# A selective scan on four engines: a third of the states' products added in pairs on GpSimd, helpers placed anew, the loop written out

## The chip, the cores and the metric

The kernel runs on one core of one Trainium2 chip. The metric is the device time of one execution in microseconds; runs of the same kernel are compared by their median. TensorE, VectorE, ScalarE, GpSimd and SyncE each run their own instruction stream and are tied by semaphores.

## What is computed

A vision tower of two layers on 64 images of 256 tokens with 192 channels, all in float32, each of its four parts followed by a residual and a layer norm:

```python
h = _L0_tok_ref(x, curve, proj_w, proj_b)             # tokens picked from the image
h = _layernorm(h + _L0_attn_ref(h, ...))              # Mamba block, 384 channels x 32 states
h = _layernorm(h + _L0_ffn_ref(h, L0_ffn_weight))
h = _layernorm(h + _L1_attn_ref(h, ...))              # a block with 16 states
h = _layernorm(h + _L1_ffn_ref(h, ...))               # 8 experts, two chosen per token, one shared
```

Nearly all that matters here is the scan of the Mamba block:

```python
dA  = jnp.exp(delta[..., None] * A)
dBx = (delta * xc)[..., None] * Bm[:, :, None, :]
def step(h, inp):
    dA_t, dBx_t, C_t = inp
    h = dA_t * h + dBx_t
    y = jnp.einsum('bdn,bn->bd', h, C_t)              # sum over the 32 states
    return (h, y)
...
y = jnp.moveaxis(ys, 0, 1) + xc * D
```

## The kernel before

A unit is two images, 512 tokens; there are 32 units. A unit's scan has 96 sub-steps: 32 states (n) times 3 chunks (c) of 128 channels, sub-step a = 3n + c. Sub-steps are taken in blocks of two (NG = 2), so block b holds a = 2b and 2b + 1. For each sub-step:

- ScalarE makes the decay of a, 128x512 (line 927, three sub-steps ahead), and for each state the input scaled by B, token-major, in sT (line 938).
- TensorE turns sT to channel-major in PSUM, four 128x128 transposes into D[a % 2] (`fill`, line 676, one sub-step ahead). It waits for the scan of a - 2.
- VectorE scans: h = decay * h + D along the 512 tokens (`scan`, line 1227), into a ring of four blocks (NX = 4). The first scan of a block waits until TensorE has read the block four before.
- GpSimd multiplies a block of two by the row of C, spread over all partitions (`weigh`, line 1376, 128x1024), in place.
- TensorE adds the product, transposed, to y[c] in PSUM: four 128x128 transposes that accumulate (`add_up`, line 691, four sub-steps behind). y thus sums over the states. At state 0 it first adds xc times D (line 685).
- SyncE spreads two rows of C per six sub-steps to c_rep (`replicate`, line 399).

Everything else of the tower (embedding, projections, convolutions, router, experts, norms) is cut into small helpers that run between the sub-steps of the scan. The table AT gives each helper on each engine a due step: "mul5": 193 on TensorE means that it runs in the slot two units later at sub-step 193 - 192 = 1; a negative number means that it runs in the slot of the unit before, a number from 96 to 191 in that of the unit after. Within a sub-step the order is fixed: TensorE does fill(j + 1), the helpers due at j, then add_up(j - 4); GpSimd does the product of block (j - 2)/2, then helpers; VectorE the scan of j, then helpers; SyncE the next row pair of C, then helpers. BANK says which of the three PSUM banks T0 to T2 a helper uses; a later helper waits until the bank's last user is done. The helpers named below: embed, x0T, xz, zt, taps0, gate0, BC, delta, soft, duT prepare the next unit's scan; actT, outproj, x1T, ffn, xnT, w_in, taps1, xd, dt, states, w_out, x3T, gate, route, cwT finish the layers of the unit before; up, mul and down are the experts (mul of expert e on GpSimd multiplies by the routing weight's row in crep, which holds one expert at a time and is filled by crep e on SyncE); rstd, norm, prenorm and bias are the norms' parts on GpSimd; res4 and norm4 end a unit.

The slots of the units run one after the other in `run_units`: from -1 to 3 and from 30 to 33 written out, and 4 to 29 in a loop of 13 turns with two units each, where the numbers to wait for are computed in registers.

Of the kernel before, what the change touches and what calls it, by code (L numbers as in the profile page):

```python
# [28 lines left out]
NG = 2  # L29
# [4 lines left out]
SUM_BEHIND, TAIL_BEHIND = 4, 5  # L34
NH = 5
# [9 lines left out]
def columns(widths):  # L45

    at, start = {}, 0
    for name, w in widths:
# [64 lines left out]
PLAN = {e: [[(name, a // SUBS) for name, a in at.items() if a % SUBS == j] for j in range(SUBS)] for e, at in AT.items()}  # L113


class Unit:

# [10 lines left out]
def build(nc, pixels, curve, p128, p96, fold, out, units=UNITS):  # L128
    ctx = ExitStack()
    with ctx:  # L130
# [192 lines left out]
        def run_units(eng, body):  # L323
# [8 lines left out]
            for n in range(min(units, 4)):  # L332
                one(n, n % 2)
# [1140 lines left out]
```

## Time and profile before

| | us |
|---|---|
| median of 3 runs | 6980.59 |
| lowest and highest | 6967.11, 6990.21 |
| profiled execution | 6987.1 |
| its span, first to last instruction | 6985.1 |

| engine | busy us | share of the span |
|---|---|---|
| TensorE (matmul) | 6221.1 | 89% |
| VectorE | 5909.3 | 85% |
| ScalarE | 5549.4 | 79% |
| GpSimd | 5013.7 | 72% |

Times are of one profiled execution. PE is TensorE's matmul, PEld its weight load (the two overlap), DVE VectorE, ACT ScalarE, POOL GpSimd, SP SyncE, a q behind a name its queue. The ends of matmuls are modelled, so their busy time is more than what they hold the engine for. L691 is line 691 of the kernel. "x<-y,z" is output and inputs. A bracket at the end of a row is the idle time ahead of it and what ended that. A sub-step's number is that of its scan on VectorE, counted from the unit's first scan. The mean granted clock of TensorE is 0.963 of full speed.

### The profile page before, as it was taken

Reading aid. Unit: us, or ns where it says so; the run is one execution under the profiler, and the core shown is the slowest. Engines: PE = TensorE matmul, PEld = TensorE weight load, DVE = VectorE, ACT = ScalarE, POOL = GpSimd, SP = SyncE. Lnnn points to the kernel's source line nnn. Section 1 sums busy time; section 2 is a strip of 40 time slices with the busy share of each in tenths; the row PEclk is TensorE's granted clock in tenths of the full one; section 3 lists DMA queues with packets and bytes.
Section 4 is the critical chain, followed back from the end, with each engine's and each line's share of the span. In section 5 each row is a group of like instructions: output and inputs, shape, how many; then the busy total and the mean of one; then the engine's idle time right before and its main releaser. Section 6 shows DMA issues by size and latency. Waiting matters only on the chain.

```text
span 6985.1 us, 121043 instructions
## 1 busy us (share of the span) xinstructions
PE 6221.1 (89%) x37468; PEld 4758.8 (68%) x37468; DVE 5909.3 (85%) x7927; ACT 5549.4 (79%) x9861; POOL 5013.7 (72%) x2790
## 2 busy tenths in 40 slices
PE   5899999988899988899989999889999889999986
PEld 3676677766677766677666777666777666777664
DVE  4888988888888888888888888889888888888883
ACT  4888888878888878888788888788888778888871
POOL 3777777767687767687777777677777676877772
PEclk8999999999999999999999999999999999999997
DMA  2111111111111111111111111111111111111110
GB/s 63 49 50 54 47 53 53 60 50 55 44 60 53 58 52 52 47 57 56 54 51 50 49 57 57 52 55 47 54 53 60 51 52 47 57 56 57 53 51 20
DMA packets 131441, 366.10 MB, mean 52 GB/s; under 512 B 14017, under 2 KB 30817, under 8 KB 130529
## 3 DMA queue, kind: packets, MB, share of 16 engines
q1 hardware_dynamic: 130656, 357.47, 15.8%
q8 instruction: 341, 5.59, 0.3%
q14 instruction: 348, 2.84, 0.1%
q0 software_dynamic: 96, 0.20, 0.0%
HBM read 342.22 MB, written 15.40 MB: 51 GB/s over the span
## 4 chain that ended last, share of the span: by engine, by line
PE 37%; issue 22%; DVE 18%; POOL 14%; ACT 5%; DMA 3%; DVEq 0%; POOLq 0%; SPq 0%; ACTq 0%
PE D L676 9%; PE y L691 9%; POOL h L1376 9%; DVE h L1227 6%; PE T L561 5%; PE T L444 4%; POOL hid L1346 3%; PE T L599 2%; DVE T L1041 2%; PE T L549 2%; DVE T L1180 2%; POOL delta L1352 2%; ACT sT L938 1%; DMA crep<-cw_dram 1%; ACT decay L927 1%
## 5 line engine op out<-in xcount | busy, mean ns | idle before, releaser
L1376 POOL TENSOR_TENSOR h<-h,c_rep 128x1024 f32<-128x1024 f32 x1536 | 3662.9, 2395 | 1522.5 <-DVE h L1227 1478.3
L1227 DVE TENSOR_TENSOR_SCAN h<-decay,D 128x512 f32<-128x512 f32 x3072 | 3628.8, 1209 | 620.5 <-PE D L676 542.4
L927 ACT ACTIVATE decay<-delta,w 128x510 f32<-128x510 f32 x3072 | 2192.5, 714 | 484.4 <-DVE h L1227 476.7
L938 ACT ACTIVATE sT<-duT,Bt 128x384 f32<-128x384 f32 x4096 | 2374.4, 604 | 52.5 <-PE D L676 52.1
L676 PE MATMUL D<-w,sT 128*128 128x128 f32 x12288 | 1914.5, 279 | 310.8 <-DVE h L1227 190.9
L691 PE MATMUL y<-w,h 128*128 128x128 f32 x12288 | 1906.3, 278 | 21.2 <-POOL h L1376 21.2
L691 PEld LDWEIGHTS y<-w,h 128*128 128x128 f32 x12288 | 1493.8, 144 | 567.6 <-issue 492.4
L676 PEld LDWEIGHTS D<-w,sT 128*128 128x128 f32 x12288 | 1456.7, 144 | 391.1 <-DVE h L1227 223.8
L561 PE MATMUL T<-xeT,w 96*128 96x512 f32 x2304 | 1093.6, 600 | 1.4 <-DVE hid L1163 0.8
L561 PEld LDWEIGHTS T<-xeT,w 96*128 96x128 f32 x2304 | 402.8, 193 | 311.9 <-issue 308.2
L1180 DVE SCALAR_TENSOR_TENSOR T<-convin,w,T 128x512 f32<-128x512 f32 x576 | 430.0, 746 | 15.5 <-ACT T L842 5.1
L549 PE MATMUL T<-w,hid 128*128 128x192 f32 x2304 | 412.6, 330 | 25.0 <-POOL hid L1346 21.4
L549 PEld LDWEIGHTS T<-w,hid 128*128 128x128 f32 x2304 | 373.1, 191 | 35.8 <-POOL hid L1346 20.6
L1346 POOL TENSOR_TENSOR hid<-hid,crep 128x512 f32<-128x512 f32 x256 | 326.3, 1275 | 94.8 <-DMA crep<-cw_dram 82.8
L824 ACT ACTIVATE hid<-T 128x512 f32<-128x512 f32 x288 | 169.2, 587 | 241.2 <-PE T L561 178.0
L629 PE MATMUL T<-xc,w 128*128 128x512 f32 x576 | 274.4, 604 | 19.9 <-DVE hid L1157 18.2
L1163 DVE TENSOR_TENSOR hid<-hid,T 128x512 f32<-128x512 f32 x288 | 194.0, 674 | 85.7 <-PE T L561 84.3
L599 PE MATMUL T<-w,S 96*128 96x384 f32 x512 | 246.1, 628 | 5.2 <-DVE gz L1197 3.5
L1157 DVE SCALAR_TENSOR_TENSOR hid<-hid,T 128x512 f32<-128x512 f32 x288 | 192.6, 669 | 64.6 <-ACT hid L824 62.5
L1041 DVE SCALAR_TENSOR_TENSOR T<-small,w,T 128x512 f32<-128x512 f32 x288 | 215.4, 748 | 12.1 <-ACT T L770 5.3
L588 PE MATMUL T<-S,w 96*128 96x512 f32 x384 | 186.4, 608 | 33.6 <-DVE gz L1197 33.6
L483 PE MATMUL T<-xT,w 96*128 96x512 f32 x384 | 186.1, 607 | 23.2 <-DVE act L1048 22.3
(174 smaller groups left out, 6464.1 us busy)
## 6 DMA issues: line engine op xcount, KB each, us to landing
c_rep<-c_dram SPq DMA_DIRECT2D x512, 512.0 KB, 3.7
crep<-cw_dram SPq DMA_DIRECT2D x256, 256.0 KB, 3.6
result<-xe SPq DMA_DIRECT2D x32, 384.0 KB, 2.8
w<-in_p SPq DMA_DIRECT2D x1, 2745.0 KB, 22.5
w<-in_p SPq DMA_DIRECT2D x1, 2711.5 KB, 10.4
c_dram<-rows SPq DMA_DIRECT2D x32, 64.0 KB, 3.0
tokc<-tok_dram SPq DMA_DIRECT2D x64, 3.0 KB
h<-in_fold SPq DMA_DIRECT2D x1, 672.0 KB, 23.7
```

Of the source, the lines that this page charges most:

```text
L549: last = mm(two(bank)[:, k % 2, :], hid[:, e % NH, tok(k)], w2[:, e, :], start=(e == ROUNDS[r][0]), stop=(e == ROUNDS[r][-1]))
L561: last = mm(T[bank][:, :], w[:, c, e * INTER:(e + 1) * INTER], xeT[:, c, :], start=(c == 0), stop=(c == KM - 1))
L599: last = mm(T[bank][:, 0:DI], x0T[:, c, tok(k)], win[:, c, DI:], start=(c == 0), stop=(c == KM - 1))
L676: last = nc.tensor.transpose(D[a % ND][:, tok(k)], sT[:, n % NS, k, c * 128:(c + 1) * 128], ident)
L691: last = mm(y[c][:, tok(k)], h[:, b % NX, s, tok(k)], ident, start=False, stop=(n == DS - 1 and k == TILES - 1), is_transpose=True, skip_g ...
L927: f(halves(decay[:, a % NA, :])[:, :, 1:], halves(delta[:, U.parity, c, :])[:, :, 1:], ACT.Exp, scale=a_neg[:, c, n:n + 1]).then_inc(decay ...
L938: last = f(sT[:, n % NS, k, :], duT[:, U.parity, k, :], ACT.Copy, scale=Bt[:, U.parity, k, n:n + 1])
L1041: v.scalar_tensor_tensor(halves(T[bank][:, :]), convin1[:, m, :, t:t + L], cw1[:, m, t:t + 1], halves(T[bank][:, :]), ALU.mult, ALU.add).t ...
L1180: v.scalar_tensor_tensor(halves(T[bank][:, :]), convin0[:, :, t:t + L], cw0[:, m, t:t + 1], halves(T[bank][:, :]), ALU.mult, ALU.add).then ...
L1227: v.tensor_tensor_scan(h[:, b % NX, s, :], decay[:, a % NA, :], D[a % ND][:, :], 0.0, ALU.mult, ALU.add).then_inc(scanned.sem, 1)
L1346: g_.tensor_tensor(hid[:, e % NH, :], hid[:, e % NH, :], crep[:, :], ALU.mult).then_inc(expert_scaled.sem, 1)
L1376: g_.tensor_tensor(h[:, b % NX], h[:, b % NX], row, ALU.mult).then_inc(weighted.sem, 1)
```

## The change

It has three parts. First, PRE = (0,): of chunk 0, the products of states 0 and 1, of 2 and 3, and so on are added on GpSimd, in h, right after the block that holds the second of them, and TensorE transposes only the sum. `first_of_pair` is true for a = 0, 6, 12, ..., `second_of_pair` for a = 3, 9, 15, ...; `sums` and `joins` count how many of TensorE's sums and of GpSimd's adds lie before a. TensorE skips the first of a pair and waits for the add (a new semaphore, paired) at the second. VectorE, ahead of the first scan of a block, waits also for the add that reads a buffer of the block four before. Second, AT and BANK are replaced: nearly every helper stands at another step. Third, `run_units` writes out all 35 slots (-1 to 33) and has no loop; tests for a unit number in a register go.

```diff
+PRE = (0,)
@@ the table AT, cut to GpSimd's part
-    "POOL": {"rstd0": 108, "norm1": 109, "mul5": 215, "rstd1": 121, "prenorm": 123, "rstd_pre": -66, "mul6": 223,
-           "norm0": -64, "mul7": 224, "norm2": 136, "rstd4": 234, "bias": 141, "norm4": 244, "rstd3": 150,
-           "norm3": 152, "mul0": 168, "soft0": -23, "mul1": 170, "soft1": -20, "mul2": 175, "mul3": 179,
-           "mul4": 180, "soft2": -12},
+    "POOL": {"rstd0": 115, "norm1": 115, "rstd1": 125, "prenorm": 126, "mul5": 225, "mul6": 227, "rstd_pre": -61,
+           "mul7": 230, "norm0": -57, "norm2": 148, "bias": 148, "rstd4": 246, "norm4": 247, "rstd3": 158,
+           "norm3": 158, "mul0": 174, "soft0": -18, "mul1": 174, "soft1": -17, "mul2": 177, "mul3": 178,
+           "mul4": 182, "soft2": -9},
...
+def first_of_pair(a):
+
+    return a % CI in PRE and a // CI % 2 == 0
+
+
+def second_of_pair(a):
+
+    return a % CI in PRE and a // CI % 2 == 1
...
+def sums(a):
+
+    return a - count(first_of_pair, a)
+
+
+def joins(a):
+
+    return count(second_of_pair, a)
@@ run_units
-            one(-1, 1)
-            for n in range(min(units, 4)):
-                one(n, n % 2)
-            if units > 6:
-                with eng.Fori(2, units // 2 - 1) as j:
-                    one(j * 2, 0)
-                    one(j * 2 + 1, 1)
-            for n in range(max(4, units - 2), units + 2):
+            for n in range(-1, units + 2):
                 one(n, n % 2)
@@ add_up, TensorE
-                if s == 0:
+                if first_of_pair(a):
+                    return
+                if second_of_pair(a):
+                    pe.wait_ge(*paired.of(U, joins(a + 1)))
+                elif s == 0 or first_of_pair(a - 1):
                     pe.wait_ge(*weighted.of(U, b + 1))
@@ scan, VectorE
-                    dve.wait_ge(*summed.of(U, NG * (b + 1 - NX)))
+                    dve.wait_ge(*summed.of(U, sums(NG * (b + 1 - NX))))
+                    for k in range(NG * (b - NX), NG * (b + 1 - NX)):
+                        if first_of_pair(k):
+                            dve.wait_ge(*paired.of(U, joins(k + CI + 1)))
@@ weigh, GpSimd
+                for s in range(NG):
+                    a = NG * b + s
+                    if second_of_pair(a):
+                        mine, other = h[:, b % NX, s, :], h[:, (a - CI) // NG % NX, (a - CI) % NG, :]
+                        pool.wait_ge(*weighted.of(U, b + 1))
+                        g_.tensor_tensor(mine, mine, other, ALU.add).then_inc(paired.sem, 1)
```

Of the rest of AT, the steps that the prediction speaks of, as sub-steps of the slot in which they run, before and after: on TensorE up5 83 and 10, outproj1 10 and 16, embed1 26 and 22, mul6 14 and 28, up8 30 and 34, duT1 89 and 87, duT2 91 and 89; on VectorE soft 71 and 78, mul1 73 and 78, mul2 75 and 81, up2 75 and 81, up3 76 and 82, mul8 35 and 43, res410 40 and 46; on SyncE crep1 71 and 78, crep2 73 and 78, crep3 75 and 78.

## Rows read from the trace of the kernel before

**Rows 1.** The page, busy time and share of the span of each engine.

```profile
PE 6221.1 (89%) x37468; PEld 4758.8 (68%) x37468; DVE 5909.3 (85%) x7927; ACT 5549.4 (79%) x9861; POOL 5013.7 (72%) x2790
```

**Rows 2.** The page, chain that ended last, shares by engine.

```profile
PE 37%; issue 22%; DVE 18%; POOL 14%; ACT 5%; DMA 3%; DVEq 0%; POOLq 0%; SPq 0%; ACTq 0%
```

**Rows 3.** Waits: engine and waiting work <- releaser: us in total, times, longest us.

```profile
DVE h L1227 <- PE D L676: 542.4, 616, 15.7
POOL h L1376 <- DVE h L1227: 1478.3, 624, 10.3
PE D L676 <- DVE h L1227: 190.9, 83, 4.1
```

**Rows 4.** Windows, unit 13's slot cut at its sub-steps 42 and 78; busy us by engine.

```profile
core 0: us, PE busy (x) PEld busy (x) DVE busy (x) ACT busy (x) POOL busy (x), PEclk, DMA share, GB/s
2802.60:2880.10 77.50, 76.75 (x511) 61.92 (x509) 70.52 (x101) 69.70 (x128) 66.69 (x39) 1.00 0.17 55
2880.10:2982.70 102.60, 85.76 (x455) 60.19 (x455) 90.67 (x127) 77.78 (x136) 60.92 (x33) 0.95 0.13 39
2982.70:3015.40 32.70, 31.13 (x220) 26.66 (x218) 23.50 (x23) 26.58 (x48) 31.06 (x17) 1.00 0.29 90
```

**Rows 5.** Windows, the same slot, sub-steps 12 to 35, then 72 to 95.

```profile
2825.50:2866.50 41.00, 40.46 (x256) 30.90 (x254) 37.79 (x58) 36.72 (x66) 39.69 (x28) 1.00 0.20 65
2970.00:3015.40 45.40, 43.83 (x280) 34.62 (x278) 33.64 (x35) 36.02 (x64) 43.68 (x24) 1.00 0.26 79
```

**Rows 6.** Line 1203, once per unit: min/median/max ns, first and last start; three stretches.

```profile
L1203 DVE SCALAR_TENSOR_TENSOR S<-S x3: 1733/1734/1734, 439.0 to 856.8; 128x1536 f32<-128x1536 f32 x3
...
L1203 DVE SCALAR_TENSOR_TENSOR S<-S x26: 1731/1733/1734, 1067.1 to 6356.0; 128x1536 f32<-128x1536 f32 x26
...
L1203 DVE SCALAR_TENSOR_TENSOR S<-S x2: 1732/1733/1734, 6356.0 to 6563.7; 128x1536 f32<-128x1536 f32 x2
```

**Rows 7.** Timeline of TensorE's weight loads where the loop jumps back.

```profile
1749.21 0.52 PEld L691 LDWEIGHTS y<-w,h 128*128 128x128 f32 x4
1750.99 0.42 PEld L676 LDWEIGHTS D<-w,sT 128*128 128x128 f32 x4 [1.25 <-issue]
```

**Rows 8.** Timeline of TensorE's weight loads, transposes back to back.

```profile
3006.91 0.47 PEld L640 LDWEIGHTS T<-w,S 128*128 128x128 f32 x4
3007.34 0.47 PEld L691 LDWEIGHTS y<-w,h 128*128 128x128 f32 x4
3007.78 0.47 PEld L676 LDWEIGHTS D<-w,sT 128*128 128x128 f32 x4
```

**Rows 9.** Timeline of GpSimd: a helper's operations, then five products in a row.

```profile
2997.53 1.27 POOL L1346 TENSOR_TENSOR hid<-hid,crep 128x512 f32<-128x512 f32 x1 [1.17 <-DMA crep<-cw_dram]
2998.76 1.28 POOL L1352 TENSOR_TENSOR delta<-delta,S 128x512 f32<-128x512 f32 x1
3000.12 1.27 POOL L1355 TENSOR_TENSOR S<-delta,xc 128x512 f32<-128x512 f32 x1
3001.34 11.68 POOL L1376 TENSOR_TENSOR h<-h,c_rep 128x1024 f32<-128x1024 f32 x5
```

**Rows 10.** Groups by line: the scan, an expert's product on VectorE and GpSimd, norm2's two.

```profile
L1227 DVE TENSOR_TENSOR_SCAN h<-decay,D 128x512 f32<-128x512 f32 x3072 | 3628.8, 1209 | 620.5 <-PE D L676 542.4 <-PE y L691 25.2 <-DVE gt_ L1118 5.7
L1163 DVE TENSOR_TENSOR hid<-hid,T 128x512 f32<-128x512 f32 x288 | 194.0, 674 | 85.7 <-PE T L561 84.3
L1346 POOL TENSOR_TENSOR hid<-hid,crep 128x512 f32<-128x512 f32 x256 | 326.3, 1275 | 94.8 <-DMA crep<-cw_dram 82.8 <-DVE hid L1163 11.9
L1335 POOL TENSOR_TENSOR xs<-xs,rstd 128x768 f32<-128x768 f32 x32 | 46.9, 1467 | 2.5
L1333 POOL TENSOR_TENSOR rstd<-rstd,w 128x4 f32<-128x4 f32 x32 | 32.1, 1003 | 0.0
```

**Rows 11.** Single lines of VectorE, all operands in SBUF: min/median/max ns.

```profile
L1114 DVE TENSOR_TENSOR gt_<-gt_,w x32: 192/2381/2389, 416.4 to 6915.2; 128x32 f32<-128x32 f32 x32
L1116 DVE TENSOR_TENSOR gt_<-gt_ x32: 174/176/176, 418.8 to 6915.4; 128x16 f32<-128x16 f32 x32
```

More of the change, by code:

```diff
@@ L68, with count @@
 AT = {
[35 rows of a table removed]
-}
-BANK = {"actT0": 2, "actT1": 1, "actT2": 2, "outproj0": 0, "outproj1": 2, "x1T0": 0, "x1T1": 0, "ffn0": 1,
[7 rows of a table removed]
-PLAN = {e: [[(name, a // SUBS) for name, a in at.items() if a % SUBS == j] for j in range(SUBS)] for e, at in AT.items()}
[35 rows of a table added]
+}
+BANK = {"actT0": 0, "actT1": 2, "actT2": 0, "outproj0": 0, "outproj1": 2, "x1T0": 1, "x1T1": 1, "ffn0": 0,
[7 rows of a table added]
+PLAN = {e: [[(name, a // SUBS) for name, a in at.items() if a % SUBS == j] for j in range(SUBS)] for e, at in AT.items()}
+def first_of_pair(a):
+    return a % CI in PRE and a // CI % 2 == 0
+def second_of_pair(a):
+    return a % CI in PRE and a // CI % 2 == 1
+def count(which, a):
+    per_unit = sum(which(k) for k in range(SUBS))
+    return sum(which(k) for k in range(a % SUBS)) + a // SUBS * per_unit
+def sums(a):
+    return a - count(first_of_pair, a)
+def joins(a):
+    return count(second_of_pair, a)
 class Unit:
@@ L120, in __init__ @@
         self.n, self.parity = n, parity
-        self.has_previous = not isinstance(n, int) or n > 0
+        self.has_previous = n > 0
     def nth(self, per_unit, k):
@@ L276, in build @@
         weighted = Signal("weighted", BLOCKS)
-        summed = Signal("summed", SUBS)
+        paired = Signal("paired", joins(SUBS))
+        summed = Signal("summed", sums(SUBS))
         diag_in = Signal("diag_in", CI)
@@ L326, in role @@
                 def role(behind):
-                    there = not isinstance(n, int) or 0 <= n - behind < units
+                    there = 0 <= n - behind < units
                     return Unit(n - behind, (parity + behind) % 2) if there else None
                 body(role)
-            one(-1, 1)
-            for n in range(min(units, 4)):
-                one(n, n % 2)
-            if units > 6:
-                with eng.Fori(2, units // 2 - 1) as j:
-                    one(j * 2, 0)
-                    one(j * 2 + 1, 1)
-            for n in range(max(4, units - 2), units + 2):
+            for n in range(-1, units + 2):
                 one(n, n % 2)
@@ L867, in step @@
                     act.wait_ge(*embed_pe.of(W, i + 1))
-                    if not isinstance(W.n, int) or W.n > 1:
+                    if W.n > 1:
                         act.wait_ge(*res_dve.of(W, 2 - 2 * res_dve.per_unit))
@@ L901, in step @@
                 def step(W):
-                    if not isinstance(W.n, int) or W.n > 1:
+                    if W.n > 1:
                         act.wait_ge(*scaled.of(W, -DS))
@@ L984, in tail @@
             def tail(V, c):
-                dve.wait_ge(*summed.of(V, SUBS - CI + c + 1))
+                dve.wait_ge(*summed.of(V, sums(SUBS - CI + c + 1)))
                 part = gz[:, V.parity, :, c * 128:(c + 1) * 128]
@@ L1193, in step @@
                 def step(W):
-                    if k == 0 and (not isinstance(W.n, int) or W.n > 1):
+                    if k == 0 and (W.n > 1):
                         dve.wait_ge(*act_tp.of(W, -CI))
```

76 rows, old and new, of tables (AT, BANK) are left out of this document.

## The prediction, made before the changed kernel ran

> **What bounds the kernel now.** I read the busy shares first [rows 1]: TensorE 89%, VectorE 85%, ScalarE 79%, GpSimd 72%. No engine is idle for long, so the time is that of four engines tied together, not that of one. The chain that ended last goes the same way: 37% TensorE's work, 22% issue, 18% VectorE, 14% GpSimd [rows 2]. The waits [rows 3] show how they are tied: the scan waited 542.4 us for the transposes into D (17 us per unit), these waited 190.9 us for scans, and GpSimd's product waited 1478.3 us for scans. So GpSimd has room somewhere, and the question is where.
>
> The windows answer that. One unit's slot is 212.8 us, cut into three [rows 4]. A, sub-steps 0 to 41, 77.5 us: TensorE is busy 76.75, VectorE 70.52, GpSimd 66.69. B, sub-steps 42 to 77, 102.6 us: VectorE 90.67, TensorE 85.76, GpSimd only 60.92. C, sub-steps 78 to 95, 32.7 us: TensorE 31.13, GpSimd 31.06, VectorE 23.5. In A and C TensorE's busy time fills the clock, in B VectorE's does. The finer cut [rows 5] shows GpSimd just as full as TensorE in sub-steps 12 to 35 (39.69 of 41.0 us, 97%) and 72 to 95 (43.68 of 45.4 us, 96%). Room on GpSimd is in B (42 us) and in sub-steps 0 to 11.
>
> **The change part by part.** 1. TensorE's transposes. With PRE = (0,) the steps a = 0, 6, 12, ... of a unit are no longer summed on TensorE; each is added on GpSimd to step a + 3. Sixteen of 96 groups of four transposes go. Back to back such groups start 0.43 to 0.44 us apart [rows 8]; that is the real price, since the busy time per instruction is modelled. Saved: 16 x 0.44 = 7.0 us per unit. Evenly spread, 7 of the pairs lie in A, 3 in C, 6 in B. Where TensorE is full (A, C, and 72 to 77) eleven of them count: 4.8 us per unit, 153 us in 32 units. The six of B lie beside VectorE, and are worth at most their 2.6 us. The new plan puts a helper of TensorE into nearly every sub-step whose sum is gone (those with remainder 4 by 6: up5 at 10, outproj1 at 16, embed1 at 22, mul6 at 28, up8 at 34, ...), which is how that time could be used.
>
> 2. GpSimd's adds. Each is 128x512 with both inputs in SBUF. The trace has no such add; the nearest rows are products of that shape, 1275 ns [rows 10], and the one that waits for its predecessor starts 0.08 us after it [rows 9]. The bound below is the product's rate in a row, 11.68 us for five of double size, half of 2.34, 1.17 us [rows 9]; the bound above is 1.28 plus 0.08. I take 1.35, since the add too waits for the product it follows. 16 x 1.35 = 21.6 us per unit, 691 us in all; GpSimd goes from 5013.7 to some 5705 us, 82% of the old span. On this engine the add costs three times what the four transposes cost on TensorE. An add on VectorE would be 0.67 us as its own product of that size [rows 10], but VectorE has no room in B. The Trainium skill (GPSIMD Reference, section 4.1, Engine selection) sends an elementwise add of a tile to VectorE and calls GpSimd about two times slower for two inputs; the rows agree with 1275 against 674 ns, and by that rule the change would put 10.8 us on VectorE instead of 21.6 on GpSimd.
>
> 3. Side work placed anew. What counts is what crosses the borders of A, B and C. On GpSimd mul0, mul1, soft0 and soft1 go from B to C (two of 1.28 and two pairs of 2.55, 7.6 us), and norm2 from A to B (1.47 + 1.00 = 2.5 us [rows 10]). GpSimd in A and C together: 97.75 busy now, plus ten adds 13.5, plus 7.6, less 2.5 = 116.4 us. Norm0 stands at 39 and its 2.9 us can run into B: 113.5. Both are above the 110.2 us that A and C take now, so there GpSimd becomes the bound. At the 96 to 97% that it reaches where it is full it would be 117 us; without idle time 113.5. I take the middle, near 115: +4.6 us. In B VectorE loses soft (1.73 [rows 6]) and mul1, mul2, up2, up3 (0.67 each), and gains mul8 and res410 (at most 0.67 each): -3.1 us. To this comes up to 2.6 us of part 1; I take half, so B is -4.4 us. Sum of 1 to 3: +0.2 us per unit, 6 us in all: nothing. From both sides: -4.8 (GpSimd hides everything, and TensorE's eleven groups are won) to +6.4 (rival R2).
>
> 4. New waits. TensorE waits for the add at the sum of a + 3, and the next fill of D stands behind it, which the scan needs. A product and an add behind scan 6m+3 take 2.36 + 1.35 us, then sum and fill 0.6 each: 4.9 us, while the scans ahead of 6m+9 take 5 x 1.21 = 6.05 us. VectorE's scan 6m+8 waits for the same add, since h has four buffers: 3.7 us against 4 x 1.21 = 4.8. So at full pace both fit with about 1.1 us left, as long as GpSimd isn't behind; when it is, its own load (part 3) sets the time. Queued behind that scan is all of VectorE's side work. In C GpSimd has mul0, soft0, mul1 at sub-step 78 and soft1 at 79; crep holds one row, so mul1 waits for a DMA issued after mul0, now 1.17 us with a product between [rows 9]; soft0 covers it likewise. SyncE holds crep1 to crep3 at 78 ahead of the next c_rep, which is needed only at GpSimd's sub-step 86. Nothing for these.
>
> 5. Units written out. The slots in the loop are those of units 4 to 29. The once-per-unit instruction of line 1203 starts at 1067.1 and 25 units later at 6356.0: 211.56 us each [rows 6]. In the written-out slots it is (856.8 - 439.0)/2 = 208.9 and 6563.7 - 6356.0 = 207.7, on average 208.5. The difference, 3.06 us in 26 units, is 79.5 us. Part of it is seen where the loop jumps back: TensorE stands 1.25 us for nothing but issue [rows 7]. The bound below is that alone, 13 x 1.25 = 16 us; the bound above is the whole against the shortest slot, 26 x 3.9 = 101 us. I take 79.5, as like work is compared in it. The Trainium skill (Runtime: NRT & Kernel Launch, section Instruction fetch mechanics) says that a taken branch breaks the sequential prefetch of instructions; the 1.25 us agree.
>
> **The sum.** The profiled execution: 6987.1 us, of which 6985.1 are its span. Less 79.5, plus 6: 6914. The median of the runs before, 6980.6, is 6.5 us lower than that execution, so 6907, and I say 6905 us, 1.1% less.
>
> **The rivals.** R1, TensorE's relief counts in full. For it: the scan's 542.4 us behind the transposes, and helpers laid into the freed sub-steps. Against it: GpSimd's 97% in the same stretches. -4.8 us x 32 = -153: 6905 - 153 = 6752 us.
>
> R2, GpSimd takes TensorE's place in A and C and keeps half of its present idle time there. It has 12.4 us now; 6.2 kept gives 113.5 + 6.2 = 119.7, that is +9.5, less 3.1 for B: +6.4 us x 32 = +205, so 7110 us, slower. Place: sub-steps 78 to 95 and 12 to 41, where product, add and side work queue and the scans wait for h. For it: 1478.3 us of waits of GpSimd for scans, one at a time, that no plan has removed yet. Against it: it ran at 97% in places. It decides from +2.5 us per unit on, which is the loop's gain per unit.
>
> R3, the written-out units aren't faster: the shorter slots at both ends were due to less work beside them. Slots 2 and 3 have all roles, which speaks against it. 6905 + 79.5 = 6985 us, no change.
>
> R4, GpSimd holds VectorE off. Line 1114, 32 elements from SBUF, takes 2381 ns in the median and 192 at least, while line 1116 beside it takes 176 [rows 11]: it stands for the rest of a product of 2.36 us, though the scan (one input in PSUM) keeps its 1209 ns. Six such places cost some 10.7 us per unit (2.2 at line 1114); if these grow with GpSimd's share, 72 to 82%, it is +1.5 us x 32 = +48: 6953 us. The Trainium skill (GPSIMD Engine Reference, section 1, Specifications) has the two engines share their SBUF interfaces, with contention from VectorE's instructions with two SBUF inputs.
>
> **How the numbers follow.** Forecast 0.42, R1 0.19, R2 0.25, R3 0.06, R4 0.08. A measurement of this kernel tells about 0.3%, 21 us, from no change, so the bounds are 6960 and 7001. Faster: 0.33 + 0.19 + 0.01 + 0.03 = 0.56. Same: 0.05 + 0.02 + 0.03 + 0.03 = 0.13. Slower: 0.04 + 0.23 + 0.02 + 0.02 = 0.31, in the order forecast, R1, R2, R3, R4. The forecast's own range by its bounds is 6860 to 6985. The wide range goes toward both main rivals and leaves out about 0.1 on each side: 6770 to 7060.
>
> **What would show it.** TensorE's groups of line 691 fall from 12288 to 10240, 512 adds of about 1.3 us appear on GpSimd, and its busy time is near 5700 us. Slots of line 1203 are near 209 us all through and no longer differ between the ends and the middle (R3: they do). In A and C GpSimd is at 98% and more (forecast) or at 93% with scans and transposes waiting for it (R2); in R1 the wait of the scan for D falls well below 542 us and GpSimd's waits for scans stay above 500 us. What would make the prediction wrong: an add far from 1.3 us, GpSimd idle in C, a granted clock in B below its 0.95 (it is 1.00 in A and C [rows 4]; TensorE has less to do beside VectorE there), or a helper now late that stops TensorE (duT1 and duT2 follow soft1 and soft2 by eight and two sub-steps, thirteen and seven before).

## The result, and the profile after

| | before | after |
|---|---|---|
| median, us | 6975.05 | 6648.28 |
| lowest and highest | 6967.11, 6990.21 | 6646.73, 6649.02 |
| ratio, 95% interval | | 0.9529 (0.9511 to 0.9547) |
| span of the profiled execution | 6985.1 | 6644.9 |

The change makes the kernel 4.7% faster, 327 us; 1.1% were forecast, and the time lies below the range. The page of the kernel after has the busy time of the engines (answers to [rows 1]) and the chain that ended last ([rows 2]):

```profile
PE 6008.9 (90%) x35420; PEld 4477.9 (67%) x35420; DVE 5661.8 (85%) x7927; ACT 5529.3 (83%) x9861; POOL 5594.2 (84%) x3302
...
POOL 36%; PE 22%; ACT 17%; DVE 16%; issue 7%; DMA 1%; DVEq 0%; POOLq 0%; SPq 0%; ACTq 0%
```

GpSimd rose from 72 to 84%, TensorE lost 212 us, as expected. What was not expected is VectorE: 247.5 us less busy, with the same 7927 instructions. GpSimd now leads the chain (36%, it was 14%), and issue fell from 22% to 7%. The groups by line (answer to [rows 10]; line 1410 is the new add, 1404 the product, 716 TensorE's sum, 1255 the scan):

```profile
L1404 POOL TENSOR_TENSOR h<-h,c_rep 128x1024 f32<-128x1024 f32 x1536 | 3609.7, 2367 | 682.9 <-DVE h L1255 682.8
L1255 DVE TENSOR_TENSOR_SCAN h<-decay,D 128x512 f32<-128x512 f32 x3072 | 3625.0, 1208 | 570.7 <-PE D L697 552.7 <-POOL h L1410 1.8 <-ACT decay L952 0.4
L716 PE MATMUL y<-w,h 128*128 128x128 f32 x10240 | 1592.6, 279 | 83.2 <-POOL h L1404 75.5 <-POOL h L1410 1.0
L1410 POOL TENSOR_TENSOR h<-h 128x512 f32<-128x512 f32 x512 | 655.1, 1279 | 40.2
```

The 512 adds take 1279 ns each (1.35 us with its wait was taken), the transposed sums are 10240. GpSimd's idle time ahead of its product fell from 1522.5 to 682.9 us. The waits, answer to [rows 3]:

```profile
DVE h L1255 <- PE D L697: 552.7, 653, 15.7
PEld y L716 <- POOL h L1404: 189.1, 258, 3.7
PEld D L697 <- ACT sT L963: 176.6, 300, 6.3
```

The scan waits as long for its transposes as before (552.7 for 542.4 us). Unit 13's slot cut at sub-steps 42 and 78, as in [rows 4]:

```profile
2684.65:2760.90 76.25, 72.32 (x467) 56.56 (x466) 69.72 (x98) 69.16 (x125) 75.00 (x46) 1.00 0.17 57
2760.90:2847.40 86.50, 76.86 (x429) 55.61 (x428) 79.20 (x126) 72.04 (x131) 64.25 (x38) 0.96 0.14 45
2847.40:2884.80 37.40, 36.31 (x216) 26.66 (x214) 27.92 (x26) 31.47 (x55) 35.31 (x22) 1.00 0.25 78
```

A and C together take 113.65 us (110.2 before, near 115 forecast), with GpSimd at 97% there. B takes 86.5 us where 98.2 were forecast and 102.6 stood before. So nearly all of the miss is in B, 11.7 us in this slot, where VectorE's busy time fell by 11.5 us instead of 3.1. (A part of the loop's gain, which the forecast counts apart, lies in B too, and this slot was longer than the mean before. Over the whole kernel the miss is 6905 - 6648 = 257 us, 8.0 us per unit.)

Line 1228 after is line 1203 before (answer to [rows 6]):

```profile
L1228 DVE SCALAR_TENSOR_TENSOR S<-S x3: 2350/2673/2677, 452.4 to 852.0; 128x1536 f32<-128x1536 f32 x3
...
L1228 DVE SCALAR_TENSOR_TENSOR S<-S x27: 1757/2671/2718, 1051.6 to 6246.1; 128x1536 f32<-128x1536 f32 x27
```

A slot is (6246.1 - 1051.6)/26 = 199.8 us in the middle and (852.0 - 452.4)/2 = 199.8 at the beginning. The single lines of VectorE, answers to [rows 11] (1114 before is 1139 after, 1116 is 1141), and the scan over the 16 states, 1099, that was line 1074 before:

```profile
L1139 DVE TENSOR_TENSOR gt_<-gt_,w x32: 191/193/194, 429.1 to 6570.7; 128x32 f32<-128x32 f32 x32
L1141 DVE TENSOR_TENSOR gt_<-gt_ x32: 174/174/177, 429.4 to 6570.9; 128x16 f32<-128x16 f32 x32
L1099 DVE TENSOR_TENSOR_SCAN small<-small x32: 681/682/683, 381.7 to 6541.7; 64x256 f32<-64x256 f32 x32
```

Line 1139 takes 193 ns in the median; its twin took 2381. In the kernel before, VectorE stood in such operations behind GpSimd: the profile counts them as busy from their start, but they do not end before GpSimd's product does. Such an operation is called held below, and the time that it takes beyond its own is the hold. The six places of the prediction cost 10.7 us per unit. In the kernel after, three other places cost 3.0 us: line 1228 above (2671 ns, where its twin took 1733), and these two:

```profile
L1081 DVE SCALAR_TENSOR_TENSOR small<-small x32: 416/1380/1387, 375.9 to 6538.5; 64x256 f32<-64x256 f32 x32
L1150 DVE TENSOR_TENSOR gt_<-gt_ x32: 184/1330/1352, 439.7 to 6575.6; 128x32 f32<-128x32 f32 x32
```

The difference, 7.7 us per unit, is VectorE's 247.5 us.

### The profile page after: what moved, and what is told of

Its sections match the earlier page's. It is cut to its first block, busy times and chain, and to the rows that moved or that the text cites. A ratio compares the mean times of both kernels' runs of the same rounds, so it can differ in the third digit from the quotient of the medians.

```text
span 6644.9 us, 101406 instructions
## 1 busy us (share of the span) xinstructions
PE 6008.9 (90%) x35420; PEld 4477.9 (67%) x35420; DVE 5661.8 (85%) x7927; ACT 5529.3 (83%) x9861; POOL 5594.2 (84%) x3302
## 4 chain that ended last, share of the span: by engine, by line
POOL 36%; PE 22%; ACT 17%; DVE 16%; issue 7%; DMA 1%; DVEq 0%; POOLq 0%; SPq 0%; ACTq 0%
POOL h L1404 23%; DVE h L1255 8%; ACT sT L963 5%; ACT decay L952 4%; PE D L697 4%; POOL h L1410 4%; PE y L716 3%; PE T L582 3%; POOL hid L1374 2%; PE T L609 2%; DVE T L1205 2%; PE T L504 2%; POOL delta L1380 2%; PE T L650 1%; PE T L620 1%
## 5 line engine op out<-in xcount | busy, mean ns | idle before, releaser
L1404 POOL TENSOR_TENSOR h<-h,c_rep 128x1024 f32<-128x1024 f32 x1536 | 3609.7, 2367 | 682.9 <-DVE h L1255 682.8
L1255 DVE TENSOR_TENSOR_SCAN h<-decay,D 128x512 f32<-128x512 f32 x3072 | 3625.0, 1208 | 570.7 <-PE D L697 552.7
L697 PEld LDWEIGHTS D<-w,sT 128*128 128x128 f32 x12288 | 1436.8, 143 | 489.0 <-ACT sT L963 176.6
L716 PE MATMUL y<-w,h 128*128 128x128 f32 x10240 | 1592.6, 279 | 83.2 <-POOL h L1404 75.5
L716 PEld LDWEIGHTS y<-w,h 128*128 128x128 f32 x10240 | 1224.9, 143 | 542.4 <-issue 328.6
L1410 POOL TENSOR_TENSOR h<-h 128x512 f32<-128x512 f32 x512 | 655.1, 1279 | 40.2
L609 PE MATMUL T<-S,w 96*128 96x512 f32 x384 | 233.5, 741 | 111.3 <-ACT S L855 111.3
L1380 POOL TENSOR_TENSOR delta<-delta,S 128x512 f32<-128x512 f32 x96 | 122.7, 1278 | 103.6 <-DVE S L1228 103.6
```

The source lines that it names most:

```text
L609: last = mm(T[bank][:, :], win[:, c, m * 128:(m + 1) * 128], x0T[:, c, :], start=(c == 0), stop=(c == KM - 1))
L697: last = nc.tensor.transpose(D[a % ND][:, tok(k)], sT[:, n % NS, k, c * 128:(c + 1) * 128], ident)
L716: last = mm(y[c][:, tok(k)], h[:, b % NX, s, tok(k)], ident, start=False, stop=(n == DS - 1 and k == TILES - 1), is_transpose=True, skip_g ...
L1255: v.tensor_tensor_scan(h[:, b % NX, s, :], decay[:, a % NA, :], D[a % ND][:, :], 0.0, ALU.mult, ALU.add).then_inc(scanned.sem, 1)
L1404: g_.tensor_tensor(h[:, b % NX], h[:, b % NX], row, ALU.mult).then_inc(weighted.sem, 1)
L1410: g_.tensor_tensor(mine, mine, other, ALU.add).then_inc(paired.sem, 1)
```

## The experiments

Ratios are against the kernel before on the same chip. "Slot" is the mean of the slots of units 4 to 29, from the starts of the scans in each trace; it was 211.5 us before. "Plan" is the placement of the helpers, that is the tables AT and BANK: the old plan is that of the kernel before, the new one that of the kernel after.

**Taking the change apart.** e1 is the kernel before, written out:

```diff
-            one(-1, 1)
...
-            for n in range(max(4, units - 2), units + 2):
+            for n in range(-1, units + 2):
                 one(n, n % 2)
```

> The kernel before with run_units written out and nothing else. Both theories below agree: the loop's slots fall from 211.56 us to the 208.5 us of the written-out ones, 26 x 3.06 = 80 us less than before, so about 6895 us (ratio 0.989). If the shorter slots at both ends were due to less work beside them: 6975 us, ratio 1.00.

6921.16 us, ratio 0.991 (0.9893 to 0.9927), 62.6 us less than before. The slot is 209.0 us. The loop's price is real and a little less than forecast (79.5).

e2 is the kernel after with the loop put back:

```diff
-            for n in range(-1, units + 2):
-                one(n, n % 2)
+            one(-1, 1)
+            for n in range(min(units, 4)):
+                one(n, n % 2)
+            if units > 6:
+                with eng.Fori(2, units // 2 - 1) as j:
+                    one(j * 2, 0)
+                    one(j * 2 + 1, 1)
+            for n in range(max(4, units - 2), units + 2):
+                one(n, n % 2)
```

> The changed kernel (pairs, new plan) with the loop of the kernel before put back. If the loop's price is the jump and the registers, it is the same as before, 80 us: 6728 us, ratio 0.965. If it depends on how full TensorE is, less: the new plan has TensorE's lightest stretch at the end of a slot (7.1 us of transposes and helpers in 8.1), so the jump might be hidden: 6680 us.

6751.4 us, 0.9663 (0.9647 to 0.9679): the loop costs 103 us here, more than in the old plan, though the jump falls into TensorE's lightest stretch. Both expectations were low. In the mean slot the first six sub-steps take 11.67 instead of 9.44 us and the last six 9.32 instead of 8.10. A part of this is TensorE's clock, whose two levels are 1.2 and 2.4 GHz. Around the jump ahead of unit 14 TensorE stands 3.70 and 1.77 us for nothing but issue (line 704 is the fill, 723 the sum):

```profile
2923.85 0.71 PEld L704 LDWEIGHTS D<-w,sT 128*128 128x128 f32 x4 [3.70 <-issue]
...
2926.76 0.29 PEld L723 LDWEIGHTS y<-w,h 128*128 128x128 f32 x2 [1.77 <-issue]
```

The first six sub-steps of unit 14 in e2, and then in the kernel after:

```profile
2922.99:2937.55 14.56, 12.22 (x71) 11.55 (x72) 9.26 (x10) 8.32 (x15) 7.85 (x4) 0.67 0.13 39
2884.81:2894.26 9.45, 9.01 (x72) 8.19 (x71) 9.04 (x12) 8.60 (x16) 9.32 (x5) 1.00 0.21 67
```

The granted clock is 0.67 instead of 1.00, so for two thirds of these 14.56 us TensorE ran at the lower level. In the kernel before, with the loop too, it is 1.00 there.

e3 is the kernel after without pairs, e4 the kernel after with the old plan:

```diff
-PRE = (0,)
+PRE = ()
```

> The changed kernel with PRE = (): new plan, written out, every product transposed on TensorE, no adds on GpSimd. Theory H (the gain beyond the loop is that VectorE's operations with two SBUF inputs no longer stand behind a product of GpSimd, 7.9 us per unit, which is a matter of the plan alone; the pairs are worth nothing): 6650 us, within 40. Theory P (the gain beyond the loop is TensorE's relief): it is lost here, 6895 us.

```diff
-    "SP": {"crep5": 192, "img": -95, "crep6": 225, "crep7": 229, "store": 245, "cw": 170, "crep0": 171,
+    "SP": {"img": -82, "crep6": 223, "crep7": 224, "store": 242, "cw": 159, "crep0": 167, "crep1": 167,
...
-BANK = {"actT0": 0, "actT1": 2, "actT2": 0, "outproj0": 0, "outproj1": 2, "x1T0": 1, "x1T1": 1, "ffn0": 0,
+BANK = {"actT0": 2, "actT1": 1, "actT2": 2, "outproj0": 0, "outproj1": 2, "x1T0": 0, "x1T1": 0, "ffn0": 1,
...
```

> The changed kernel with AT and BANK of the kernel before: pairs and written out, old plan. Theory H: VectorE's operations are held as before, so about 6895 us, plus what GpSimd's adds cost where it was full (up to 200 us more). Theory P: TensorE's relief comes here too, 6895 less 150 to 250, so 6650 to 6750 us.

e3: 6683.32 us, 0.9568 (0.955 to 0.9586). e4: 7202.79 us, 1.0313 (1.0296 to 1.0331). With e1 and the kernel after these make a square, all four written out:

| median, us | no pairs | pairs |
|---|---|---|
| old plan | 6921 (e1) | 7203 (e4) |
| new plan | 6683 (e3) | 6648 (after) |

The pairs alone cost 282 us in the old plan and bring 35 us in the new one. The plan alone brings 238 us. So most of the 327 us is the placement of helpers, and the pairs pay only together with it. (62.6, 238 and 35 us add up to 335: the kernel before took 6983.73 us on the chip of e1 to e4, and 6975.05 where the kernel after was measured.) The page's row of engines for e1, e3 and e4:

```profile
PE 6199.6 (90%) x37468; PEld 4747.2 (69%) x37468; DVE 5905.5 (85%) x7927; ACT 5546.3 (80%) x9861; POOL 5015.3 (73%) x2790
```

```profile
PE 6169.3 (92%) x37468; PEld 4726.9 (71%) x37468; DVE 5605.0 (84%) x7927; ACT 5531.0 (83%) x9861; POOL 4974.7 (74%) x2790
```

```profile
PE 6152.8 (85%) x35420; PEld 4631.9 (64%) x35420; DVE 5969.9 (83%) x7927; ACT 5561.4 (77%) x9861; POOL 5662.8 (79%) x3302
```

From e1 to e3 VectorE is busy 300.5 us less while TensorE's and ScalarE's work stays. In e4 it is the other way: GpSimd's waits for the scan fall only to 1048.3 us and TensorE stands more behind its products. The stretch from 30 to 35 grows from 13.48 to 16.97 us, 78 to 89 from 21.95 to 25.51: where GpSimd was full [rows 5] an add goes onto the time. That is the prediction's rival R2, with the old plan instead of the new one. A part of the 282 us is the clock as well, see below.

**What holds VectorE.** The timeline of e1 around route0, VectorE and then GpSimd (lines 1107 and 1369 are 1114 and 1376 of the kernel before):

```profile
3137.02 2.32 DVE L1220 TENSOR_TENSOR_SCAN h<-decay,D 128x512 f32<-128x512 f32 x2
3139.25 0.15 DVE L1105 TENSOR_SCALAR gt_<-gt_ 128x32 f32<-128x32 f32 x1
3139.44 2.38 DVE L1107 TENSOR_TENSOR gt_<-gt_,w 128x32 f32<-128x32 f32 x1
3141.85 0.17 DVE L1109 TENSOR_TENSOR gt_<-gt_ 128x16 f32<-128x16 f32 x1
...
3139.41 2.35 POOL L1369 TENSOR_TENSOR h<-h,c_rep 128x1024 f32<-128x1024 f32 x1 [0.46 <-DVE h L1220]
```

Route0 follows scan 65, which completes a block. GpSimd starts its product at 3139.41, VectorE's second operation comes 0.03 us later and ends at 3141.82, with the product at 3141.76. In the kernel after the same helper follows scan 68, the first of its block:

```profile
3022.85 1.21 DVE L1255 TENSOR_TENSOR_SCAN h<-decay,D 128x512 f32<-128x512 f32 x1
3024.09 0.69 DVE L1213 SCALAR_TENSOR_TENSOR xc<-T,xc 128x512 f32<-128x512 f32 x1
3024.70 0.17 DVE L1137 TENSOR_SCALAR gt_<-gt_ 128x32 f32<-128x32 f32 x1
3024.91 0.19 DVE L1139 TENSOR_TENSOR gt_<-gt_,w 128x32 f32<-128x32 f32 x1
...
3019.71 4.68 POOL L1404 TENSOR_TENSOR h<-h,c_rep 128x1024 f32<-128x1024 f32 x2
3028.35 2.37 POOL L1404 TENSOR_TENSOR h<-h,c_rep 128x1024 f32<-128x1024 f32 x1 [3.96 <-DVE h L1255]
```

GpSimd has nothing to do from 3024.4 to 3028.35, and nothing is held. What kind of operation is held was asked with e8 and e9, in e1's route0:

```diff
-                then(v.tensor_tensor(s3, r_score.rearrange("p (k e) -> p k e", e=E),
-                                     gbias.unsqueeze(1).broadcast_to([128, TILES, E]), ALU.add))
+                then(v.tensor_scalar(r_s, r_score, 0.0, None, ALU.add))
```

> The kernel before, written out, with one operation of route0 changed from an add of two SBUF tensors to one with a constant (the router's bias is left out, so the experts chosen are others). Theory H: it takes about 170 ns instead of 2380, and the next operation with two SBUF inputs (176 ns now) is held instead, about 2.2 us. Rival (the hold hits whatever VectorE does after the scan): the changed operation still takes 2.4 us. The time stays at 6921 us in both.

```profile
L1107 DVE TENSOR_SCALAR gt_<-gt_ x32: 182/2372/2378, 416.8 to 6840.9; 128x32 f32<-128x32 f32 x32
```

6912.17 us in one run. The expectation failed: with one SBUF input and a constant it is held as long, 2372 ns. e9 has `then(v.reciprocal(r_s, r_score))` in its place.

> The kernel before, written out, with the same operation of route0 as in e8 turned into a reciprocal of one SBUF input (the bias is left out and the scores are inverted, so the experts chosen are others). In e8 an add of a constant to one SBUF input was still held, 2372 ns. Theory H2 (what holds is how an operation reads SBUF: two tensor inputs, or a plain tensor-scalar from SBUF; a reciprocal does neither, as line 1085's 1718 ns with GpSimd busy suggests): the reciprocal takes about 180 ns, and the next operation, line 1109 with two SBUF inputs, is held 2.2 us. Rival (whatever starts just behind GpSimd's product is held): the reciprocal takes 2.4 us and line 1109 its 175 ns.

```profile
L1107 DVE RECIPROCAL gt_<-gt_ x32: 352/353/354, 417.3 to 6828.8; 128x32 f32<-128x32 f32 x32
L1108 DVE TENSOR_TENSOR gt_<-gt_ x32: 176/1976/1987, 417.7 to 6829.2; 128x16 f32<-128x16 f32 x32
```

6900.47 us in one run. The reciprocal takes 353 ns and isn't held, and the next operation with two SBUF inputs is, 1976 ns. So it is not whatever comes behind the product, but what reads SBUF in certain ways: two tensors, or one tensor with a constant. The Trainium skill (GPSIMD Engine Reference, section 1, Specifications) names VectorE's instructions with two SBUF inputs or in a 2-port perf mode as those that contend with GpSimd; the first kind is seen here, and that the second is what e8 met is a reading, as the traces show no mode. That e8 and e9 are 9 and 21 us faster than e1 rests on one run of each.

**Does the time follow the holds?** e5 and e10 put the holds back into the kernel after, e10 only those of the 16 states' computation, for which nobody waits soon.

```diff
-           "gate1_1": 136, "gate1_2": 137, "mul8": 235, "res410": 238, "dt": 142, "res411": 239, "res4_st": 239,
-           "states0": 144, "states1": 144, "states2": 146, "states3": 146, "taps0a_0": -44, "taps0b_0": -43,
+           "gate1_1": 136, "gate1_2": 137, "mul8": 235, "res410": 238, "dt": 143, "res411": 239, "res4_st": 239,
+           "states0": 145, "states1": 145, "states2": 147, "states3": 147, "taps0a_0": -44, "taps0b_0": -43,
...
+           "taps0b_2": -30, "taps0c_2": -29, "gate0_2": -28, "route0": 165, "zt3": -27, "up0": 169,
+           "route1": 171, "route2": 171, "mul0": 171, "pad": 76, "up1": 173, "soft": -18, "mul1": 174,
```

> The changed kernel with VectorE's dt, states and route one sub-step later each, from even to odd ones, nothing else. Theory H (after an odd sub-step GpSimd has just got a whole block and holds VectorE's operations with two SBUF inputs for its 2.36 us product; after an even one it has no new block): some four to six holds of 1 to 2.2 us come back, 5 to 10 us per unit, 6648 + 160 to 320, so 6810 to 6970 us, and VectorE's busy time rises from 5662 by 150 us or more. Rival (parity is chance, what counts is where TensorE's helpers lie): 6648 us, within 20.

```diff
-           "states0": 144, "states1": 144, "states2": 146, "states3": 146, "taps0a_0": -44, "taps0b_0": -43,
+           "states0": 145, "states1": 145, "states2": 147, "states3": 147, "taps0a_0": -44, "taps0b_0": -43,
```

> The changed kernel with only states0 to states3 of VectorE one sub-step later (48 to 49, 50 to 51); what waits for them on TensorE stands at 55, so nobody is late. Theory H: holds of 2.7 to 4 us per unit come back and the slot grows by that, 6648 + 90 to 130 = 6740 to 6780 us. Rival (the holds are hidden, and e5's 465 us were TensorE standing behind cwT): 6648 us, within 20.

e5: 7113.53 us, 1.0192 (1.0168 to 1.0216), 465 us over the kernel after, 145 more than expected at most. Its VectorE is busy 5959.2 us, 297 more. Besides, TensorE's cwT, at the same sub-step as route2, now stands behind it (184.4 us of waits at line 557 for line 1163, 6 us at the longest), and ScalarE behind cwT. e10 is free of that: 6798.72 us, 0.9733 (0.9712 to 0.9754), 150 us over the kernel after. Its page, and its line 1099 (682 ns in the kernel after):

```profile
PE 6083.1 (89%) x35420; PEld 4562.6 (67%) x35420; DVE 5781.4 (85%) x7927; ACT 5531.5 (81%) x9861; POOL 5609.5 (83%) x3302
```

```profile
L1099 DVE TENSOR_TENSOR_SCAN small<-small x32: 683/2721/2728, 384.4 to 6693.6; 64x256 f32<-64x256 f32 x32
```

VectorE is busy 119.6 us more, and the slot grows by 5.1 us, 4.9 of it in sub-steps 48 to 53, where the helpers stand. For each us of hold the kernel lost 1.25 us. The hold isn't the only term in this: TensorE waits too, and its granted clock is lower, 0.957 over the run for 0.972 in the kernel after. Sub-steps 48 to 53 of unit 13 in the kernel after, and in e10:

```profile
2774.66:2792.36 17.70, 14.05 (x76) 11.06 (x75) 15.31 (x22) 13.39 (x26) 7.79 (x6) 0.81 0.08 31
2836.34:2858.53 22.19, 14.89 (x67) 11.66 (x66) 18.82 (x23) 13.33 (x26) 12.06 (x8) 0.77 0.08 24
```

e6 and e11 go the other way, in the kernel before, written out. e11 moves only the states; e6 moves dt and route as well, and cwT on TensorE by one:

```diff
-            "states0": 140, "states1": 140, "states2": 141, "zt0": -49, "zt1": -47, "states3": 145,
+            "states0": 142, "states1": 142, "states2": 142, "zt0": -49, "zt1": -47, "states3": 144,
```

> The kernel before, written out (6921 us), with only VectorE's states0 to states2 at 46 and states3 at 48; dt and route stay. e6 moved dt as well, for which ScalarE's next helper waits. Theory H: holds fall by 3 to 5 us per unit and the slot with them, 6921 - 100 to 160 = 6760 to 6820 us. Rival: no gain, 6921 us, or more.

```diff
-            "delta0b": -32, "delta1a": -30, "delta1b": -30, "delta2a": -29, "delta2b": -29, "cwT": 163,
+            "delta0b": -32, "delta1a": -30, "delta1b": -30, "delta2a": -29, "delta2b": -29, "cwT": 164,
...
-            "gate1_1": 133, "gate1_2": 134, "res410": 232, "dt": 139, "res411": 235, "res4_st": 235,
+            "gate1_1": 133, "gate1_2": 134, "res410": 232, "dt": 140, "res411": 235, "res4_st": 235,
...
-            "route0": 161, "route1": 163, "route2": 163, "mul0": 165, "soft": -25, "up1": 168, "mul1": 169,
+            "route0": 162, "route1": 164, "route2": 164, "mul0": 165, "soft": -25, "up1": 168, "mul1": 169,
```

> The kernel before, written out (6921 us), with dt, states and route moved from mostly odd to even sub-steps (dt 43 to 44, states0 to states2 to 46, states3 to 48, route0 to 66, route1 and route2 to 68, cwT on TensorE to 68), no pairs. Theory H: most of the 9.9 us per unit that the new plan takes off these operations goes here too; with a coarse placement at least half, so 6921 - 150 to 300 = 6620 to 6770 us. Rival: no gain, 6921 us or more, because what waits for these helpers now waits longer.

e11: 6917.81 us, 0.9903 (0.988 to 0.9926), the same as e1. The hold mostly moved: line 1067, the scan over the 16 states, fell from 2790 to 683 ns, but the operation ahead of it (1066) rose from 391 to 2444. VectorE is busy 63 us less and the time doesn't follow. e6: 7052.93 us, 1.0108 (1.0084 to 1.0132), 132 us slower than e1 with VectorE 114 us less busy. ScalarE's decay helper waits 136.8 us for dt, and the scales of sT queued behind it make TensorE wait, 300.0 us for line 931 (101.5 in e1).

e7 took two of the holds that the kernel after still has and set another helper ahead of each:

```diff
-           "taps0b_2": -30, "taps0c_2": -29, "gate0_2": -28, "route0": 164, "zt3": -27, "up0": 169,
-           "route1": 170, "route2": 170, "mul0": 171, "pad": 76, "up1": 173, "soft": -18, "mul1": 174,
+           "taps0b_2": -30, "taps0c_2": -29, "gate0_2": -28, "route0": 164, "zt3": -27, "up0": 170,
+           "route1": 170, "route2": 170, "mul0": 171, "pad": 76, "up1": 173, "mul1": 174, "soft": -18,
```

> The changed kernel with two of VectorE's helpers set ahead of held ones, to use the time of the hold: up0 from sub-step 73 to 74, ahead of route1, and mul1 ahead of soft in sub-step 78. Theory H: the holds at route1 (about 1 us) and soft (0.94 us) shrink by up to 0.67 each, 10 to 40 us less than the changed kernel, so 6610 to 6640 us. Rival: soft is what GpSimd's soft0 waits for in a stretch where GpSimd is full, and the delay costs as much: 6648 us or up to 40 more.

6656.0 us, 0.9538 (0.9519 to 0.9557): VectorE is busy 15 us less and the time 8 us more, with an interval that overlaps that of the kernel after. There is no gain.

**Phase or order.** e13 (the new plan without pairs) and e14 (the old one) move every helper due before sub-step 79 by one, on all engines, so that their order stays and, but for the border at 79, only their phase against the scan's blocks of two and states of three changes. The first lines of e14's edit:

```diff
-    "SP": {"img": -82, "crep6": 223, "crep7": 224, "store": 242, "cw": 159, "crep0": 167, "crep1": 167,
+    "SP": {"img": -81, "crep6": 224, "crep7": 225, "store": 243, "cw": 160, "crep0": 168, "crep1": 168,
```

> The new plan without pairs (e3, 6683 us), every helper due before sub-step 79 one sub-step later on all five engines, order kept. VectorE's dt, states and route go from even to odd sub-steps, right behind the scan that completes a block. Theory H (phase against the blocks): VectorE's busy time rises by 5 to 9 us per unit and the slot by 5 to 11, so 6683 + 160 to 350 = 6840 to 7030 us. Rival (the relative order of the helpers is what the plan won): within 30 us of 6683.

> The kernel before, written out (e1, 6921 us), shifted in the same way. dt, route0, route1 and route2 go from odd to even sub-steps, states0 and states1 from even to odd. Theory H: the holds of route (4.3 us per unit) and of dt (1.05) go, those of states stay, so VectorE's busy time falls by about 5 us per unit and the time by 100 to 170 us, to 6750 to 6820 us. Rival: within 30 us of 6921.

e13: 7208.61 us, 1.0331 (1.0308 to 1.0354), 525 us over e3. e14: 7086.22 us, 1.0155 (1.013 to 1.0179), 165 us over e1. Their pages:

```profile
PE 6344.7 (88%) x37468; PEld 4812.0 (67%) x37468; DVE 5845.8 (81%) x7927; ACT 5570.7 (77%) x9861; POOL 4977.5 (69%) x2790
```

```profile
PE 6276.8 (89%) x37468; PEld 4784.7 (68%) x37468; DVE 5792.4 (82%) x7927; ACT 5548.3 (78%) x9861; POOL 5017.9 (71%) x2790
```

The holds went where expected: VectorE is busy 240.8 us more in e13 and 113.1 us less in e14 (line 1107, the router's, is back at 192 ns). The time didn't follow them: e14 is slower with less of them, and e13 loses twice what they explain. The rest goes with waits for other helpers, as here in e14, where ScalarE's scale of B (line 931, three parts per state) comes late for TensorE's fill (line 669):

```profile
PE D L669 <- ACT sT L931: 377.2, 238, 7.0
PEld D L669 <- ACT sT L931: 448.8, 300, 7.2
POOL rstd L1288 <- DVE mv L973: 469.1, 98, 24.8
```

(In e1 they are 101.5, 127.8 and 199.0 us.) So holds alone don't make a plan: one sub-step for all helpers before 79 costs 2.4% with the old plan and 7.9% with the new one. The helpers from 79 on stayed, so those on the two sides of that border also came closer by one sub-step; how much of the loss is that, no run shows.

**What TensorE's clock adds.** The slower runs also have a lower granted clock. One minus the clock, times the span, is the TensorE time that a run lost to the lower level; if TensorE set the pace everywhere, the run would be longer by all of it. So the last column is an estimate of the most that the clock can have added, from the granted clocks and spans of the profiled executions (the clocks have three digits, so each entry is good to some 7 us):

| from, to | what changes | median, us | granted clock | clock's part at most, us |
|---|---|---|---|---|
| e1, e3 | new plan | -238 | 0.966, 0.970 | -35 |
| after, e2 | loop back | +103 | 0.972, 0.965 | +50 |
| e1, e4 | pairs, old plan | +282 | 0.966, 0.948 | +139 |
| after, e10 | states later | +150 | 0.972, 0.957 | +106 |
| after, e5 | dt, states, route later | +465 | 0.972, 0.940 | +241 |
| e1, e6 | dt, states, route to even sub-steps | +132 | 0.966, 0.947 | +138 |
| e3, e13 | all shifted | +525 | 0.970, 0.950 | +159 |
| e1, e14 | all shifted | +165 | 0.966, 0.960 | +48 |

In e2 and e10 the clock is lower where TensorE stood more, so it enlarges what something else began. It explains little of the new plan's gain, but at most 106 of the 150 us of e10, and it could be all that e6 lost; no run separates it further.

**Which pairs are worth their add.** e12 leaves out three pairs, e15 two:

```diff
+ALONE = (0, 12, 84)
...
-    return a % CI in PRE and a // CI % 2 == 0
+    return a % CI in PRE and a // CI % 2 == 0 and a % SUBS not in ALONE
...
-    return a % CI in PRE and a // CI % 2 == 1
+    return a % CI in PRE and a // CI % 2 == 1 and a % SUBS - CI not in ALONE
```

> The changed kernel without three of its 16 pairs, those whose first step is 0, 12 or 84: in these stretches the kernel without pairs (e3) was faster by 0.28, 0.84 and 0.4 us, GpSimd being full there. If the stretches add up, 1.5 us per unit less, 48 us: 6600 us. If each pair only moves the queue to the next stretch: 6648 us, within 15.

> The changed kernel without two of its 16 pairs, those that start at 0 and 12. Leaving out the one at 84 as well (e12, 6640 us) made the stretch from 84 slower (13.74 for 13.33 us). If that pair pays where it is, 0.4 us per unit less: 6627 us. If not, 6640 us, within 5.

e12: 6639.91 us, 0.9507 (0.9489 to 0.9524). e15, with (0, 12): 6642.23 us, 0.9513 (0.9495 to 0.9532). The slot without the three is 199.55 for 199.75 us: the stretch from 12 gains 0.66 us and that from 18 gives back 0.43. Both are some 0.1% under the kernel after, with intervals that overlap its own, so they can't be told from it; leaving out pairs moves the queue on and doesn't shorten it.

## Why the prediction was wrong, point by point

- **What bounds the kernel.** The reading of A, B and C held: GpSimd became the bound in A and C (113.65 us, near 115 forecast). Read as far as it was, it said nothing of why VectorE was busy in B.
- **Part 1, the transposes.** The count was right (10240). What they bring is small: with the adds, 35 us in the new plan. R1, their full gain of 153 us, is out.
- **Part 2, the adds.** 1279 ns measured, 1.35 us with the wait taken. GpSimd's busy time is 5594 us, 5705 forecast: the adds took 36 us less, as 1.35 us held a wait that isn't busy time, and the products' busy time fell by 53 us (2395 to 2367 ns in the mean).
- **Part 3, the new placement, is the step that failed.** I counted only which helpers cross the borders of A, B and C, each with a fixed duration, and came to -3.1 us for VectorE's work in B. The durations weren't fixed: 10.7 us per unit of them were time behind GpSimd's products, and how much of that there is depends on the sub-step at which a helper stands. In the kernel after it is 3.0 us. VectorE's busy time in B fell by 11.5 us, and B took 86.5 us where 98.2 were forecast. With e1 and e3 the plan alone is worth 238 us, where the forecast had nothing. [rows 11] had it in plain sight, 192 ns at least against 2381 in the median; I used it only in R4, and there scaled it up with GpSimd's load. It fell while the load rose. R4 had the mechanism and the wrong sign.
- **Part 4, the new waits.** Nearly right: the scan waited 1.8 us in all for an add, TensorE 11.3 + 1.0 us.
- **Part 5, the loop.** 79.5 us forecast, 62.6 measured in the old plan (e1) and 103 in the new one (e2). The end slot that I averaged in, 207.7 us, was shorter than a written-out slot in the middle, 209.0. That the loop costs more in e2 goes with a granted clock of 0.67 behind a jump, which I hadn't counted. R3 is out: the slots are 199.8 us at the beginning and in the middle.
- **R2, slower by GpSimd,** is what the pairs do in the old plan: +282 us, 205 over the forecast were given. That the new plan avoids it I had no way to price with sums by stage.
- **What stays open.** The plan brings 238 us, and with it VectorE's busy time falls by 300 us. In e10 a hold costs its length and more in the new plan, though at most 106 of the 150 us came through TensorE's clock. In e6, e11 and e14 less hold brought nothing in the old plan: in e6 and e14 the moved helpers made others late, and in e11 the scan waited 46 us more for its transposes (590.1 for 543.9 us), for a reason that stays open. How much of the 238 us is the holds alone, and how much the rest of the fit, these runs don't separate.

## What to carry to other kernels

Before a group's mean is used as the price of a moved operation, look at its least and its median: where they are far apart (192 and 2381 ns), part of the duration is a wait for another engine, and it depends on where the operation stands, here right behind the scan that gives GpSimd a new block. Work shifted to an engine is not to be judged apart from the schedule around it: the same exchange of transposes for adds cost 282 us in one placement and brought 35 in the other. And in a pipeline with in-order helpers, freeing one engine by moving one helper helps only if nobody waits for that helper in turn.

## What the runs showed of the hardware that I had not expected

A product of GpSimd (2.35 us in the timeline of e1) holds VectorE's operations with two SBUF inputs until it ends (2.38 us for 128x32), and also an add of a constant to one SBUF tensor (2372 ns for 32 columns, e8), but neither a reciprocal from SBUF (353 ns, e9) nor the scan with one input in PSUM (1208 ns). It works the other way too. In the kernel before, the product that started 0.17 us behind VectorE's 1.73 us operation of line 1203 took 3.80 us:

```profile
439.04 1.73 DVE L1203 SCALAR_TENSOR_TENSOR S<-S 128x1536 f32<-128x1536 f32 x1
439.21 3.80 POOL L1376 TENSOR_TENSOR h<-h,c_rep 128x1024 f32<-128x1024 f32 x1 [3.55 <-DVE h L1227]
```

In the kernel after no product takes more than 2398 ns, and that operation is the one held, 2671 ns. A loop turn of two units cost 62.6/13 = 4.8 us in one plan, where TensorE stood 1.25 us at a jump [rows 7], and 103/13 = 7.9 us in the other, where it stood 3.70 and 1.77 us and the granted clock of the next six sub-steps was 0.67.
